# Eight cores, two chained matrix products: products of zeros at the start, smaller loads of the second weight, and a last unit in two halves

**Trace summary.** How to read it: one execution, slowest core, us unless ns; L and a number is a source line. 1 busy time by engine, 2 the same in 40 slices (tenths; PEclk the granted TensorE clock), 3 DMA queues, 4 the chain that set the end, 5 groups by cost and what they waited for, 6 DMA issues and landing times.

```text
span 259.0 us, 2973 instructions; the slowest of 8 cores (256.5 to 259.0 us)
## 1 busy us (share of the span) xinstructions
PE 248.2 (96%) x1138; PEld 181.3 (70%) x1138; DVE 186.7 (72%) x216; ACT 96.8 (37%) x123; POOL 20.8 (8%) x29
## 2 busy tenths in 40 slices
PE   0999999999999999999999999999999999999993
PEld 0788876568888888888888888888886644444441
DVE  2535466978797987997987976897278559997442
ACT  3625442217636245654244275211546302022000
POOL 0510000200100300301101100020000000200000
PEclk9999999999999999999999999999999999999999
DMA  7789999955849859679588488522469622111222
GB/s 157 247 228 252 238 279 314 299 163 182 221 143 287 232 147 266 201 197 274 169 236 240 145 247 226 167 91 68 134 163 302 228 81 84 59 70 74 84 81 81
DMA packets 17518, 47.64 MB, mean 184 GB/s; under 512 B 2080, under 2 KB 2080, under 8 KB 14944
## 3 DMA queue, kind: packets, MB, share of 16 engines
q1 hardware_dynamic: 17424, 47.19, 62.1%
q0 software_dynamic: 80, 0.26, 0.3%
HBM read 43.25 MB, written 4.19 MB: 183 GB/s over the span
## 4 chain that ended last, share of the span: by engine, by line
PE 92%; DMA 5%; DVE 1%; SPq 1%; ACT 0%; issue 0%
PE bank L572 21%; PE bank L489 21%; PE bank L490 21%; PE bank L491 21%; DMA w_raw<-w 3%; PE bank L528 3%; DMA x_raw<-x_turned 2%; PE bank L488 1%; PE bank L558 1%; PE bank L498 1%; PE bank L501 1%; PE bank L504 0%; PE bank L535 0%; SPq L210 0%; DVE result L441 0%; DVE w_split L366 0%
## 5 line engine op out<-in xcount | busy, mean ns | idle before, releaser
L489 PE MATMUL bank<-w_split,x_split 128*128 128x512 f32 x252 | 98.5, 391 | 0.5 <-DVE w_split L366 0.5
L491 PE MATMUL bank<-w_split,x_split 128*128 128x512 f32 x252 | 98.1, 389 | 0.0
L490 PE MATMUL bank<-w_split,x_split 128*128 128x512 f32 x252 | 98.1, 389 | 0.0
L297 ACT ACTIVATE w_split<-w_raw 128x512 fp32r<-128x512 f32 x68 | 43.0, 632 | 98.4 <-PE bank L491 72.7
L366 DVE TENSOR_TENSOR w_split<-w_raw,w_split 128x512 fp32r<-128x512 f32 x64 | 43.8, 684 | 45.6 <-ACT w_split L297 45.4
L572 PE MATMUL bank<-w_ints,y_turned 128*128 128x512 bf16 x256 | 55.7, 379 | 0.0
L489 PEld LDWEIGHTS bank<-w_split,x_split 128*128 128x128 f32 x252 | 47.3, 188 | 12.0 <-DVE w_split L366 1.4
L491 PEld LDWEIGHTS bank<-w_split,x_split 128*128 128x128 f32 x252 | 47.3, 188 | 9.9
L490 PEld LDWEIGHTS bank<-w_split,x_split 128*128 128x128 f32 x252 | 47.3, 188 | 9.7
L572 PEld LDWEIGHTS bank<-w_ints,y_turned 128*128 128x128 bf16 x256 | 24.9, 98 | 29.5
L303 ACT ACTIVATE w_ints<-w_ints 128x2048 bf16<-128x2048 int16 x16 | 30.4, 1902 | 26.9 <-DVE w_ints L403 26.9
(11 more groups left out here) (42 smaller groups left out, 75.9 us busy)
## 6 DMA issues: line engine op xcount, KB each, us to landing
w_raw<-w SPq DMA_DIRECT2D x68, 256.0 KB, 5.1
w_raw<-w SPq DMA_DIRECT2D x16, 1024.0 KB, 7.2
x_raw<-x_turned SPq DMA_DIRECT2D x16, 256.0 KB, 4.8
x_again<-x SPq DMA_DIRECT2D x4, 1024.0 KB, 8.2
out<-result SPq DMA_DIRECT2D x16, 256.0 KB, 2.2
labels<-label SPq DMA_DIRECT2D x1, 0.5 KB, 5.7
a_raw<-lora_a,a_row POOLq DMA_INDIRECT x1, 5.3
```

The source lines that it names most:

```text
L297: copy(w_split[:, i % SPLIT, 0, :], w_raw[:, i % RAW, :], ACT.Copy).then_inc(w_high_ready, 1)
L489: mm(bank[:, :], x_split[:, t, 0, c, :], w_split[:, s, 0, :], start=c == 0, stop=False)
L490: mm(bank[:, :], x_split[:, t, 0, c, :], w_split[:, s, 1, :], start=False, stop=False)
L491: return mm(bank[:, :], x_split[:, t, 1, c, :], w_split[:, s, 0, :], start=False, stop=False)
```

**Timings so far.**

- time, median of 3 runs: 261.96 us (261.64 to 263.09)
- the profiled execution's own time: 260.79 us
- its span, slowest core (all cores: 256.5 to 259.0): 259.0 us
- TensorE busy: 248.2 us, 96%
- VectorE busy: 186.7 us, 72%
- ScalarE busy: 96.8 us, 37%
- DMA rate over the span: 183 GB/s
- granted TensorE clock of core 1: 1.000

**Computes.**

```python
# cond: weight [2048, 2048], lora_A [5, 2048, 32], lora_B_w [2048, 32]
result = einsum('bsd,od->bso', x, weight)
low = einsum('bsd,bdr->bsr', x, lora_A[label])
y = result + einsum('bsr,or->bso', low, lora_B_w) * 0.5

def quantize(v):
    scale = clip(max(abs(v), axis=-1, keepdims=True), 1e-8, None) / 127.0
    return clip(round(v / scale), -128, 127).astype(int8), scale

w_int8, w_scale = quantize(ffn_weight)      # [2048, 2048]
y_int8, y_scale = quantize(y)
out = x + (y_int8 @ w_int8.T).astype(float32) * y_scale * w_scale.T
```

**Modification.** Thirteen products of a zeroed tile go to bank 7 before the first real product; VectorE zeroes the tile as its first instruction. The labels' load moves from behind x part 1 to behind weight part 4. Each 1 MB block of the second weight is loaded in two transfers of 512 KB, each after the weight part that is issued in the same step, where the first two blocks went ahead of it. The last output unit becomes two units of 256 columns.

```diff
--- before.py
+++ after.py
@@ -60,6 +60,7 @@
 
     together = PARTS - SPLIT
     RESULTS = 8
+    WARM = 13
 
 
     x_by = [1, 2, 3, 5, 6, 8, 9, 11, 12, 14, 15, 16]
@@ -81,6 +82,11 @@
     at = y_tops_from + NT
     late = NB - LATE
     piece_at.update({at: ("top", late), at + 1: ("top", late + 1), at + 2: ("inverse", late), at + 3: ("mult", late)})
+    w2_half_at = {A_AT - RAW + n: divmod(n, 2) for n in range(4)}
+    w2_half_at.update({A_AT + 1: (2, 0), A_AT + 2: (2, 1)})
+    for i, (kind, j) in piece_at.items():
+        if kind == "mult" and j + W2_RAW < NB:
+            w2_half_at.update({i: (j + W2_RAW, 0), i + 1: (j + W2_RAW, 1)})
     scaled_at = {piece[1]: i for i, piece in piece_at.items() if piece[0] == "mult"}
 
 
@@ -88,7 +94,9 @@
                   6: [("inverse", late + 2)], 7: [("mult", late + 2)], 8: [("inverse", late + 3)],
                   9: [("mult", late + 3)]}
 
-    out_units = [(q, t) for t in range(NT) for q in range(2)] + [(q, t) for q in range(2, NQ) for t in range(NT)]
+    whole = [(q, t) for t in range(NT) for q in range(2)] + [(q, t) for q in range(2, NQ) for t in range(NT)]
+    out_units = [(q, t, 0, BANK) for q, t in whole[:-1]]
+    out_units += [(*whole[-1], h * BANK // 2, (h + 1) * BANK // 2) for h in range(2)]
 
     with ExitStack() as ctx:
         base = [SCRATCH + 128]
@@ -117,6 +125,7 @@
         w_split = sb("w_split", [P, SPLIT, 2, BANK], F32R, SPLIT * 2 * BANK * 4)
         w_raw = sb("w_raw", [P, RAW, BANK], F32, RAW * BANK * 4)
         low_stack = sb("low_stack", [P, T], F32R, T * 4)
+        zeros = sb("zeros", [P, BANK], BF16, BANK * 2)
         w2_part = sb("w2_part", [P, 2, P], F32, 1024)
         w2_inverse = sb("w2_inverse", [P, P], F32, 512)
         ident_half = sb("ident_half", [P, P], BF16, 256)
@@ -148,6 +157,7 @@
         banks = [ctx.enter_context(nc.psum_tensor(f"bank{n}", [P, BANK], F32)) for n in range(8)]
         low_ps, spread_ps = banks[4], banks[5]
 
+        zeros_ready = sem("zeros_ready")
         constants_ready = sem("constants_ready")
         pool_step = sem("pool_step")
         label_loaded = sem("label_loaded")
@@ -212,17 +222,17 @@
             def load_x(c):
                 sp.dma_start(x_raw[:, c, :], x_turned[c]).then_inc(x_loaded[c], DMA)
 
-            def load_w2(j):
+            def load_w2(j, h):
                 if j >= W2_RAW:
                     sp.wait_ge(w2_scaled, j - W2_RAW + 1)
-                sp.dma_start(w2_raw[:, j % W2_RAW, :, :, :].rearrange("p g n i -> p (g n i)"), w2[j]
-                             ).then_inc(w2_loaded[j % W2_RAW], DMA)
+                pairs = slice(h * PAIRS // 2, (h + 1) * PAIRS // 2)
+                sp.dma_start(w2_raw[:, j % W2_RAW, pairs, :, :].rearrange("p g n i -> p (g n i)"),
+                             w2[j, :, h * D // 2:(h + 1) * D // 2]).then_inc(w2_loaded[j % W2_RAW], DMA)
 
             load_w(0)
             load_x(0)
             load_w(1)
             load_x(1)
-            sp.dma_start(labels[:, :], label).then_inc(label_loaded, DMA)
             load_w(2)
             load_x(2)
             for i in range(3, len(x_after)):
@@ -231,23 +241,19 @@
                 for c in x_after[i]:
                     load_x(c)
                 load_w(i)
+                if i == LEAD + 1:
+                    sp.dma_start(labels[:, :], label).then_inc(label_loaded, DMA)
             for i in range(len(x_after) - RAW, STREAM):
-                if i == A_AT - RAW:
-                    load_w2(0)
-                if i == A_AT - 3:
-                    load_w2(1)
                 if i + RAW < STREAM and i + RAW >= len(x_after):
                     load_w(i + RAW)
-                if i == A_AT + 1:
-                    load_w2(2)
-                if piece_at.get(i, ("", 0))[0] == "mult" and piece_at[i][1] + W2_RAW < NB:
-                    load_w2(piece_at[i][1] + W2_RAW)
+                if i in w2_half_at:
+                    load_w2(*w2_half_at[i])
             for t in range(NT):
                 sp.wait_ge(y_done, 3 * NT + t + 1)
                 sp.dma_start(x_again[t][:, :], x[t * P:(t + 1) * P, :]).then_inc(x_again_loaded[t], DMA)
-            for n, (q, t) in enumerate(out_units):
+            for n, (q, t, lo, hi) in enumerate(out_units):
                 sp.wait_ge(result_ready, n + 1)
-                sp.dma_start(out[t * P:(t + 1) * P, q * BANK:(q + 1) * BANK], result[n % RESULTS][:, :]
+                sp.dma_start(out[t * P:(t + 1) * P, q * BANK + lo:q * BANK + hi], result[n % RESULTS][:, lo:hi]
                              ).then_inc(result_stored[n % RESULTS], DMA)
             for n in range(RESULTS):
                 sp.wait_ge(result_stored[n], DMA * len(range(n, len(out_units), RESULTS)))
@@ -349,6 +355,7 @@
         def _(dve):
             v = nc.vector
             step = Steps(dve, dve_step)
+            v.memset(zeros[:, :], 0.0).then_inc(zeros_ready, 1)
 
             def x_low(c):
                 dve.wait_ge(x_high_ready, c + 1)
@@ -381,7 +388,7 @@
                 last.then_inc(low_stack_ready, 1)
 
             def w2_top(j):
-                dve.wait_ge(w2_loaded[j % W2_RAW], DMA * (j // W2_RAW + 1))
+                dve.wait_ge(w2_loaded[j % W2_RAW], 2 * DMA * (j // W2_RAW + 1))
                 if j >= 2:
                     dve.wait_ge(w2_top_ready, j - 1)
                 v.tensor_reduce(w2_part[:, j % 2, :], w2_raw[:, j % W2_RAW, :, :, :].rearrange("p g n i -> p n g i"),
@@ -433,17 +440,18 @@
                               banks[2 * (t % 2) + 1][:, :].bitcast(I16)).then_inc(y_late_taken, 1)
 
             def finish(n):
-                q, t = out_units[n]
-                cols = slice(q * BANK, (q + 1) * BANK)
+                q, t, lo, hi = out_units[n]
+                cols = slice(q * BANK + lo, q * BANK + hi)
+                part = result[n % RESULTS][:, lo:hi]
                 dve.wait_ge(o_done, n + 1)
                 if n >= RESULTS:
                     dve.wait_ge(result_stored[n % RESULTS], DMA * (n // RESULTS))
-                v.scalar_tensor_tensor(out=result[n % RESULTS][:, :], in0=out_bank(n)[:, :],
+                v.scalar_tensor_tensor(out=part, in0=out_bank(n)[:, lo:hi],
                                        scalar=y_scale[:, t:t + 1], in1=w2_scale[:, cols], op0=ALU.mult, op1=ALU.mult
                                        ).then_inc(o_taken, 1)
                 dve.wait_ge(o_taken, n + 1)
                 dve.wait_ge(x_again_loaded[t], DMA)
-                v.tensor_tensor(result[n % RESULTS][:, :], result[n % RESULTS][:, :], x_again[t][:, cols], ALU.add
+                v.tensor_tensor(part, part, x_again[t][:, cols], ALU.add
                                 ).then_inc(result_ready, 1)
 
             does = {"top": w2_top, "inverse": w2_inverses, "mult": w2_mult, "y_top": y_top}
@@ -569,10 +577,13 @@
                 else:
                     pe.wait_ge(o_taken, n - 3)
                 for c in range(C):
-                    last = mm(out_bank(n)[:, :], y_turned[t][:, c, :], w2_ints[:, q, c, :],
+                    last = mm(out_bank(n)[:, lo:hi], y_turned[t][:, c, :], w2_ints[:, q, c, lo:hi],
                               start=c == 0, stop=c == C - 1)
                 last.then_inc(o_done, 1)
 
+            pe.wait_ge(zeros_ready, 1)
+            for n in range(WARM):
+                mm(banks[7][:, :], zeros[:, 0:P], zeros[:, :], start=True, stop=True)
             first_part()
             for i in range(1, (NQ - 1) * PARTS + together):
                 part(i)
```

**Predicted.** The prediction took TensorE to bound the kernel, working 248.2 of 259.0 us; 1.3 (first products) + 0.2 (second weight) + 0.7 (tail) = 2.2 us off 261.96 gave 259.8 us, range 258.6 to 261.3.

**Effect.** Slower: a run takes 7.0% more time than it did.

The changed kernel takes 280.28 us (median of 4, 280.12 to 280.39), against 262.52 us for the kernel before in the same comparison. The ratio is 1.0699, with a 95% interval of 1.0666 to 1.0733. (The kernel before had 261.64 to 263.09 us three times, and 295.78 us in a fourth execution that the ratio leaves out.)

A forecast was written before the change was run, and what follows sets the result against it.

The forecast's parts named there:

- only three things can pay: TensorE works 248.2 of 259.0 us, so gains can come only from the first products, 0.5 us of waits, and the tail.
- late zeros: At the start: if the zero products end past 7 us, the front's 1.5 us returns as waits, giving 261.3 us or 262.
- full transfers: Transfers, filling 87% to 94% of 20 to 60 us, may not keep up with an earlier start: 261.3 us or 262.
- The first products: Part 0's twelve products: zeros end it near 8.7 instead of 10.66 us; x part 1's split leaves 1.3 of 2.1 us.
- The second weight: TensorE's 0.5 us of waits behind the weights' split: the load at 40.89 us no longer follows a 1 MB load, 0.2 us.
- The tail: Behind the last product: VectorE's 0.75 and 0.69 us, then the store; half the columns save 0.7 us, the store's fixed part stays.
- the largest term: The gain at the first products of part 0, forecast at 1.3 of the 2.2 us in all.

**Why the prediction was wrong.**

**What was measured, and its cause.** The forecast was 259.8 us, within 258.6 to 261.3; the kernel took 280.28 us. The cause is TensorE's granted clock. It fell to 0.81 of the full rate at 9.6 to 11.5 us on all eight cores of the profiled execution and stayed there some 160 us. On the slowest core the fall lasted from 11.3 to 174.5 us, in which products follow each other every 0.263 us instead of 0.227, and 163 / 0.263 x 0.036 = 22 us are lost. In two other executions of the changed kernel two or four cores did not fall; they had spans of 255.9 to 258.2 us instead of 277.2 to 278.5. That the change brings the fall on was shown by running both kernels in turn on another chip: 280.24 us in the median with six of six executions fallen, against 261.85 us with none of eleven. It is not so on every chip: on one the changed kernel took 260.37 us against 262.73 us with no fall in twelve executions, and on one the kernel before fell in six of seven. On the last of these the part that matters shows, as a matter of degree: the kernel before had at most one pair of cores fallen in any of seven executions, and with nothing but the zero products added it had three, two and four pairs fallen in three executions (281.21 to 282.05 us).

**"So only three things can pay": the step that failed.** The prediction counted TensorE's idle time (the start, one short wait, the tail) and took the rate of the products between as given. Its list of what could go wrong had late zeros and full transfers, and not the clock. Nothing in the profile before shows the fall: its clock is 1.000. But that profile also shows eight cores at full load with the real products beginning at half rate, and the change replaces just that beginning.

**The level, the reach and the end of the fall.** The clock fell by pairs of cores (with the zeros alone added, cores 0 and 1 had a mean clock of 1.00 and cores 2 and 3 of 0.89 in one execution). It rose again after some 160 us under full load, and in executions without the fall all eight cores run these kernels at 1.00. The Trainium skill, in "TensorE: Matmul & The Clock Gate", the part on the HAM clock gate, describes a peak-current limiter that takes a whole die to 13/16 of the full clock once a third of its cores runs dense matmuls, and holds it there while the load lasts. The level agrees with the 0.81 of these traces; the reach and the end do not. Whether current is the cause no run here shows.

**The first products, forecast at 1.3 us.** The mechanism was right and the size wrong. Part 0, from the start of its first product to the end of its last, took 9.58 - 6.34 = 3.24 us on the slowest core instead of 10.82 - 5.87 = 4.95, but part 1 waits for the split of x part 1. The forecast read its gain from one core, where part 1 began at 10.66 us and its operand was ready at 9.34. Over the eight cores part 1 began at 9.4 to 10.7 us before, mean 10.14, and at 9.6 to 10.0 us after, mean 9.81: 0.33 us. On the chip without the fall it was 9.3 to 11.0, mean 10.09: nothing. There, cores that waited 1.8 to 2.6 us for it also had a stretch at a granted clock of 0.50 (from 10.8 to 14.2 us on core 0). With the zeros taken out the kernel took 260.69 us against 260.37 with them, ratios of 0.9915 and 0.9912 to the kernel before. Cores without such a dip were 0.3 us shorter with the zeros (257.1 us in the mean against 257.4), but nine of twelve executions had a core with the dip's mean clock, and two of ten without the zeros. In the time of the slowest core the zeros brought nothing.

**The second weight, forecast at 0.2 us.** Not settled. TensorE's idle time between 12 and 60 us was 0 to 1.1 us a core before, 0 to 0.4 us in one profile of the changed kernel without zeros and 0 to 2.3 us in another: they vary more between executions than the term. The 2.3 us were a single wait for the split of a weight part, so such waits come with the halved loads too, and that core's mean clock from 30 to 40 us, behind the wait, was 0.83. The transfers' share from 20 to 60 us, which the forecast gave as 87% to 94%, was 0.94, 0.99, 0.97 and 0.65 in the four stretches of 10 us on core 1.

**The tail, forecast at 0.7 us.** About right in size. From the start of the last scaling to the end of the span the mean over the eight cores was 4.11 us before; in the three profiles of the changed kernel it was 3.67, 3.42 and 3.33 us, so 0.44 to 0.78 us less. It was 3.22 and 3.24 us in the two profiles without the zeros, and 4.21 us with the last unit whole and nothing but the zeros added. VectorE's share of the gain is 0.53 us: its two operations on half the columns take 0.48 and 0.43 us where the whole took 0.75 and 0.69, and not half of that. The store and the end behind them took 2.63 us before, and 2.28 to 2.73 us in those five profiles. One core alone would mislead here too: on core 1, whose rows on the chip without the fall stand below, it went from 2.85 to 3.02 us, which would leave a gain of 0.35 us.

```profile
254.23 0.48 DVE L449 SCALAR_TENSOR_TENSOR result<-bank,y_scale,w_scale 128x256 f32<-128x256 f32 x1 [0.80 <-PE bank L580]
254.75 0.43 DVE L454 TENSOR_TENSOR result<-result,x_again 128x256 f32<-128x256 f32 x1
```

**The sum.** Where the clock does not fall, the time drops by 2.36 us (260.37 against 262.73), about the 2.2 forecast. That agreement is luck: the largest term was not there, since the gain stays without the zeros, and only the tail's 0.7 us is borne out. Which of the other parts gives the rest, some 1.6 us, stays open.

**What stays open.** That the zeros bring the fall on rests on two things: with the zeros as the only edit more pairs of cores fell on one chip, and the other parts of the change act after the fall has begun, save for a labels' load of 0.5 KB. They were not tried alone on a chip where the kernel before never falls. Whether it matters that the products ahead are of zeros, or only that the real ones begin early at the full rate, is open too: with changing data in place of the zeros one execution took 258.86 us and one 293.92. An idle stretch behind part 0 is hardly the reason: with seven further zero products in it, the kernel still took 280.84 and 281.00 us in two of eleven executions. The executions of 294 to 303 us, which came with and without the zeros, are not explained.

**What to carry to other kernels.**

Before making all cores reach the full rate earlier, count what a fall of the clock would cost over the dense stage: here 22 us, against a hoped-for 1.3 us. Compare such a change on more than one chip, look at the granted clock of every core first, and count executions, and the cores fallen in each, instead of trusting a median, for the same edit was 0.9% faster on one chip and 7% slower in two other comparisons. Read a start-up wait and a tail from all cores: one core promised 1.3 us at the start where the mean over the cores was 0.33, and one core showed 0.35 us at the tail where the mean was 0.78.

**What the hardware showed that was not expected.**

- One fall of the granted clock to 0.81 lasts some 160 us (from about 11.3 to 174.5 us on core 2, from about 9.6 to 170.5 us on core 0) and ends while TensorE is still fully busy; the kernel then runs on at 1.00 to its end.
- It comes by pairs of cores: 0 and 1, 2 and 3, 4 and 5, 6 and 7, the two cores of a pair within about 0.2 us of each other, in the three profiles that have it.
- Chips differ: the same kernel before fell in six of seven executions on one, and in none of eleven on another.
- With the zeros added, more pairs of cores fell on a chip that already had the fall: three, two and four pairs against at most one.
- An idle stretch of 1.8 to 2.6 us soon after the first products was followed by a granted clock of 0.50 on four cores, until about 14.2 us on core 0; the four other cores, with stretches of up to 0.6 us, kept 1.00.
